# h, q and k made block by block beside row 0 of the scores, with two score banks in that row

## What was changed

The block ahead of the steps is gone. h is still made in chunks of eight tiles, but q and k in blocks of four tiles (512 nodes, one step's worth), and each engine's order is written out: the first two chunks of h, the blocks 0 to 3 and parts of what follows come ahead of row 0, the rest is spread over its steps. Each hand-over lies about one step behind its producer. q and k are scaled straight from their banks; before, ScalarE first copied them to SBUF (L315). The subtraction that makes the low float16 part goes from VectorE to GpSimd. Since six of eight banks then serve h, q, k, their transposes and the support sum, row 0 has two score banks in place of four, and a step makes its tiles two by two. The temporaries lie in tensors that are used only later. From row 1 on nothing is changed. The diff, cut to its core (the bodies of the functions left out do the operations of before on four or eight tiles):

```diff
@@ -113,7 +113,7 @@
 
-        names = """loaded x_loaded rest_loaded ones_ready setup_chain
+        names = """loaded x_next x_loaded rest_loaded ones_ready setup_chain
...
@@ -141,288 +141,6 @@
-        with ExitStack() as pro:
...
+
+        xt = nb_t[0:D + 1, :, :].rearrange("p b i -> p (b i)")
+        w_sb = w_lin[0:D + 1, 0:D]
+        wqk_sb = w_lin[0:D + 1, D:3 * D]
+        ht = x1[0:D + 1, 0:CH * P]
+        sqh = x1[:, 2 * S:3 * S].rearrange("p (t d) -> p t d", d=D)
+        sqqk = x1[:, 3 * S:4 * S].rearrange("p (t d) -> p t d", d=D)
+        qk32 = [x1[:, (4 + i) * S:(5 + i) * S].rearrange("p (t c d) -> p t c d", c=2, d=D) for i in range(2)]
+        parts16 = [x1[:, (6 + i) * S:(7 + i) * S].bitcast(F16).rearrange("p (t c e d) -> p t c e d", c=2, e=2, d=D)
+                   for i in range(2)]
+        smalls = relu_sum[:, :, :].rearrange("p k t -> p (k t)")
+        sigh, th, vh, uh, fh = (degree[:, i * CH:(i + 1) * CH] for i in range(5))
+        sigqk, uqk, gqk, e2, c2, c2s, *pairs = (
+            smalls[:, i * CH:(i + 1) * CH].rearrange("p (t c) -> p t c", c=2) for i in range(12))
+        tqk, vqk, fqk = pairs[0:2], pairs[2:4], pairs[4:6]
+
+
+        h_bank = [bank[i] for i in (5, 2, 0, 2, 5, 2, 5, 2)]
+        h_before = (None, None, None, 1, 0, 3, 4, 5)
+        lin_qk = [bank[6 + i][:, :].rearrange("p (t c d) -> p t c d", c=2, d=D) for i in range(2)]
+        stacks = bank[3][:, :].bitcast(F16)
+        st_q, st_k = stacks[:, 0:S], stacks[:, S:2 * S]
+
+        def score_bank(s, t):
+
+            return sc[t % 2] if s < NB else sc[t]
...
+            sp.dma_start(xt[:, CH * P:2 * CH * P], x_t[:, CH * P:2 * CH * P]).then_inc(m["x_next"], 16)
+            sp.dma_start(xt[:, 2 * CH * P:N], x_t[:, 2 * CH * P:N]).then_inc(m["x_loaded"], 16)
...
+                    if s == NB and t < 2:
+                        pe.wait_ge(prod_ready[t + 2], s)
+                    score(s, t)
...
+            def linear_h(n):
+                if n == 1:
+                    pe.wait_ge(m["x_next"], 16)
+                if n == 2:
+                    pe.wait_ge(m["x_loaded"], 16)
+                if h_before[n] is not None:
+                    pe.wait_ge(m["h_rows_ready"], h_before[n] + 1)
+                for t in range(CH):
+                    c = (n * CH + t) * P
+                    mm = pe.matmul(h_bank[n][:, t * D:(t + 1) * D], xt[:, c:c + P], w_sb, start=True, stop=True)
+                mm.then_inc(m["lin_h_ready"], 1)
+
+            def turn_h(n):
+                pe.wait_ge(m["h_ready"], n + 1)
+                for i in range(CH // 2):
+                    t = n * CH + 2 * i
+                    mm = pe.transpose(h_bank[n][:, i * P:(i + 1) * P],
+                                      h[:, t:t + 2, :].rearrange("p t d -> p (t d)"), ident[:, :])
+                mm.then_inc(m["h_t_ready"], 1)
+
+            def linear_qk(j):
+                pe.wait_ge(m["h_rows_ready"], j // 2 + 1)
+                if j >= 2:
+                    pe.wait_ge(m["qk_ready"], j - 1)
+                for t in range(T):
+                    c = (j % 2 * T + t) * P
+                    mm = pe.matmul(bank[6 + j % 2][:, t * P:(t + 1) * P], ht[:, c:c + P], wqk_sb,
+                                   start=True, stop=True)
+                mm.then_inc(m["lin_qk_ready"], 1)
+
+            def turn_qk(j):
+                pe.wait_ge(m["hi_ready"], j + 1)
+                pe.wait_ge(m["lo_ready"], j + 1)
+                if j >= 1:
+                    pe.wait_ge(m["stacks_a"], j)
+                for t in range(T):
+                    for c, st in enumerate((st_q, st_k)):
+                        mm = pe.transpose(st[:, t * P:(t + 1) * P], parts16[j % 2][:, t, c, :, :]
+                                          .rearrange("p c d -> p (c d)"), ident16[:, :])
+                mm.then_inc(m["stack_t_ready"], 1)
...
+            pe.wait_ge(m["loaded"], 16 * 4)
+            pe.wait_ge(m["ones_ready"], 5)
+            linear_h(0)
+            linear_h(1)
+            turn_h(0)
+            linear_qk(0)
+            linear_qk(1)
+            turn_h(1)
+            linear_h(2)
+            linear_qk(2)
+            turn_qk(0)
+            linear_qk(3)
+            turn_qk(1)
+            turn_h(2)
+            linear_h(3)
+            linear_qk(4)
+            for s in range(NB):
+                pe.wait_ge(m["stacks_a"], s + 1)
+                if s == 0:
+                    pe.wait_ge(m["q2_ready"], 1)
+                for t in (0, 1):
+                    if s >= 1:
+                        pe.wait_ge(prod_ready[t + 2], s)
+                    score(s, t)
                 if s >= 1:
                     support(s - 1)
-                    if is_lower(s - 1):
-                        neighbours(s - 1)
+                for t in (2, 3):
+                    pe.wait_ge(prod_ready[t - 2], s + 1)
+                    score(s, t)
+                if s + 2 < NB:
+                    turn_qk(s + 2)
+                if s + 5 < NB:
+                    linear_qk(s + 5)
+                if s % 2 == 0 and s // 2 + 3 < NCH:
+                    turn_h(s // 2 + 3)
+                if s % 2 == 0 and s // 2 + 4 < NCH:
+                    linear_h(s // 2 + 4)
+            for s in range(NB, STEPS):
+                scores(s)
+                support(s - 1)
+                if is_lower(s - 1):
+                    neighbours(s - 1)
...
+            def square_qk(j):
+                act.wait_ge(m["lin_qk_ready"], j + 1)
+                if j >= 1:
+                    act.wait_ge(m["ratio_qk_ready"], j)
+                act.activation(sigqk, lin_qk[j % 2][:, :, :, 0], ACT.Sigmoid)
+                act.activation(sqqk, bank[6 + j % 2][:, :].rearrange("p (t d) -> p t d", d=D), ACT.Square)\
+                    .then_inc(m["sig_qk_ready"], 1)
...
+            act.wait_ge(m["loaded"], 16 * 4)
+            act.activation(ex[:, 0:3], sc_in[:, ES:ESK + 1], ACT.Exp).then_inc(m["exps_ready"], 1)
+            square_h(0)
+            square_h(1)
+            rows_h(0)
+            square_qk(0)
+            square_qk(1)
+            rows_h(1)
+            high(0)
+            square_h(2)
+            high(1)
+            square_qk(2)
+            stack(0)
+            square_qk(3)
+            stack(1)
+            rows_h(2)
+            high(2)
+            square_h(3)
+            for s in range(NB):
+                attention(s, (0, 1))
+                if s + 4 < NB:
+                    square_qk(s + 4)
+                if s % 2 == 1 and (s + 7) // 2 < NCH:
+                    square_h((s + 7) // 2)
+                attention(s, (2, 3))
+                if s + 2 < NB:
+                    stack(s + 2)
+                if s + 3 < NB:
+                    high(s + 3)
+                if s % 2 == 0 and s // 2 + 3 < NCH:
+                    rows_h(s // 2 + 3)
+            for s in range(NB, STEPS):
+                attention(s)
...
+            def ratio_qk(j):
+                t, v = tqk[j % 2], vqk[j % 2]
+                dve.wait_ge(m["sig_qk_ready"], j + 1)
+                if j >= 1:
+                    dve.wait_ge(m["ratio_qk_ready"], j)
+                if j >= 2:
+                    dve.wait_ge(m["factor_qk_ready"], j - 1)
+                    dve.wait_ge(m["qk_ready"], j - 1)
+                follow(dve.tensor_tensor(t, sigqk, e2, ALU.mult))
+                follow(dve.tensor_scalar(t, t, 1.1, None, ALU.add))
+                follow(dve.tensor_reduce(uqk.rearrange("p t c -> p (t c)"), sqqk[:, :, 1:D], AX.X, ALU.add))
+                follow(dve.tensor_scalar(uqk, uqk, 1e-8, None, ALU.max))
+                dve.reciprocal(uqk, uqk)
+                follow(dve.tensor_tensor(v, t, t, ALU.mult))
+                dve.scalar_tensor_tensor(out=v, in0=v, scalar=-1.0, in1=uqk, op0=ALU.add, op1=ALU.mult)\
+                    .then_inc(m["ratio_qk_ready"], 1)
+
+            def scale_qk(j):
+                dve.wait_ge(m["factor_qk_ready"], j + 1)
+                if j >= 1:
+                    dve.wait_ge(m["qk_ready"], j)
+                if j >= 2:
+                    dve.wait_ge(m["hi_ready"], j - 1)
+                    dve.wait_ge(m["lo_ready"], j - 1)
+                follow(dve.tensor_tensor(gqk, fqk[j % 2], c2, ALU.mult))
+                dve.tensor_tensor(qk32[j % 2][:, :, :, 1:D], lin_qk[j % 2][:, :, :, 1:D],
+                                  gqk.unsqueeze(3).to_broadcast([P, T, 2, D - 1]), ALU.mult)
+                dve.tensor_tensor(qk32[j % 2][:, :, :, 0], tqk[j % 2], c2s, ALU.mult).then_inc(m["qk_ready"], 1)
...
+            constants()
+            ratio_h(0)
+            scale_h(0)
+            ratio_h(1)
+            scale_h(1)
+            ratio_qk(0)
+            ratio_qk(1)
+            scale_qk(0)
+            scale_qk(1)
+            ratio_h(2)
+            swap_queries(0)
+            ratio_qk(2)
+            scale_h(2)
+            ratio_qk(3)
+            scale_qk(2)
+            ratio_h(3)
+            for s in range(NB):
```

(182 more changed lines are left out.)

264 lines of the change are left out of this document (3 added, 261 removed).

## What the kernel has to compute

```python
def lorentz_linear(x, W, b, scale):
    h = x @ W.T + b
    time = jax.nn.sigmoid(h[:, :1]) * jnp.exp(scale) + 1.1
    xn = h[:, 1:]
    sq = jnp.clip(jnp.sum(xn * xn, axis=-1, keepdims=True), 1e-08, None)
    s = (time * time - 1.0) / sq
    return jnp.concatenate([time, xn * jnp.sqrt(s)], axis=-1)
# layer 0
h = lorentz_linear(x, W, b, scale)
q = lorentz_linear(h, Wq, bq, scale_q)
k = lorentz_linear(h, Wk, bk, scale_k)
qm = jnp.concatenate([-q[:, :1], q[:, 1:]], axis=-1)
att = adj * jax.nn.sigmoid((2.0 + 2.0 * (qm @ k.T)) / att_scale + att_bias)
support = att @ h
inner = -support[:, :1] ** 2 + jnp.sum(support[:, 1:] ** 2, axis=-1, keepdims=True)
out0 = support / jnp.sqrt(jnp.clip(jnp.abs(-inner), 1e-08, None))
x = layernorm(x + out0)
# layer 1
deg = jnp.clip(jnp.sum(adj, axis=1, keepdims=True) + 1.0, 1.0, None)
z = jnp.concatenate([x, (adj @ x + x) / deg], axis=1) @ W1 + b1
out = jax.nn.relu(z)
x = layernorm(x + out / jnp.maximum(jnp.linalg.norm(out, axis=1, keepdims=True), 1e-12))
```

## Where the time went without the edit

| what | value |
|---|---|
| measured time, median of 3 | 1512.16 us (1511.58 to 1512.43) |
| the profiled execution's own time | 1512.5 us |
| its span | 1510.7 us |
| TensorE matmul busy | 1455.9 us (96%) |
| VectorE / ScalarE / GpSimd busy | 882.6 / 849.1 / 291.4 us |
| chain that ended last | TensorE 89%, VectorE 3% |
| sigmoid of a score tile (L698) | x1024, mean 749 ns over the kernel |
| product with a tile of the square (L735) | x1024, mean 689 ns |
| first adjacency square asked for after the first ten | at 110.65 us |
| support of row 0 saved (L650) | at 165.0 us |

### One profiled run, no edit

The page is one execution under the profiler, slowest core; times in us unless marked ns, Lnnn a source line. Parts: engine busy times, 40 slices in busy tenths (PEclk is TensorE's granted clock), DMA queues, the critical chain, the costliest instruction groups (busy, mean ns, idle before and its releaser), DMA issues.

```text
span 1510.7 us, 23658 instructions
## 1 busy us (share of the span) xinstructions
PE 1455.9 (96%) x9056; PEld 638.0 (42%) x9056; DVE 882.6 (58%) x1568; ACT 849.1 (56%) x1530; POOL 291.4 (19%) x657
## 2 busy tenths in 40 slices
PE   5969999999999999999999999999999999999994
PEld 5944444444444444444443434333333333333342
DVE  3757777676666656555564645545455454545377
ACT  3668777676665656555554545445444344434267
POOL 3530203022030303020020302003021030030257
PEclk9659999999999999999999999999999999999997
DMA  9008879697787868687776878678777777777881
GB/s 310 39 12 307 295 262 334 270 315 286 278 318 268 323 241 354 244 340 264 306 284 263 348 271 348 248 280 321 296 308 279 271 311 286 309 293 291 322 360 43
DMA packets 61769, 419.15 MB, mean 277 GB/s; under 512 B 7061, under 2 KB 11350, under 8 KB 11415
## 3 DMA queue, kind: packets, MB, share of 16 engines
q1 hardware_dynamic: 61656, 417.64, 72.5%
HBM read 415.52 MB, written 2.10 MB: 276 GB/s over the span
## 4 chain that ended last, share of the span: by engine, by line
PE 89%; DVE 3%; ACT 0%; issue 0%; POOLq 0%; POOL 0%
PE bank L546 29%; PE bank L533 15%; PE bank L536 15%; PE bank L571 14%; PE bank L558 14%; PE bank L580 1%; DVE h L771 1%; PE bank L594 1%; DVE neighbour_t L745 0%; PE bank L588 0%; DVE q_row_swapped L780 0%; DVE x_of_row L781 0%; DVE product L787 0%; DVE k_stack L779 0%; ACT k_stack L691 0%
## 5 line engine op out<-in xcount | busy, mean ns | idle before, releaser
L698 ACT ACTIVATE bank<-bank,score_constants 128x512 f32<-128x512 f32 x1024 | 706.6, 749 | 550.4 <-PE bank L536 549.9
L735 DVE TENSOR_TENSOR product<-bank,adjacency_ring 128x512 f32<-128x512 f32 x1024 | 665.2, 689 | 288.0 <-ACT bank L698 287.2
L546 PE MATMUL bank<-product,h 128*64 128x512 f32 x2048 | 482.2, 592 | 0.0
L533 PE MATMUL bank<-q_stack,k_stack 128*64 128x512 f16 x2048 | 394.8, 381 | 2.6 <-PEq L182 2.6
L536 PE MATMUL bank<-q_row_swapped,k_stack 128*64 128x512 f16 x2048 | 394.0, 380 | 0.0
L745 DVE TENSOR_TENSOR neighbour_t<-bank,neighbour_t 128x512 f32<-128x512 f32 x136 | 94.0, 691 | 284.3 <-PE bank L571 284.3
L571 PE MATMUL bank<-adjacency_ring,one_and_x 128*64 128x512 f32 x1088 | 255.1, 593 | 0.0
L546 PEld LDWEIGHTS bank<-product,h 128*64 128x64 f32 x2048 | 144.6, 137 | 193.0 <-issue 148.0
L558 PE MATMUL bank<-adjacency_ring,one_and_x 128*64 128x512 f32 x960 | 225.9, 592 | 0.0
L845 POOL TENSOR_TENSOR work_a<-support_nat 128x256 f32<-128x256 f32 x16 | 9.8, 614 | 1052.7 <-ACT support_nat L658 1052.7
L536 PEld LDWEIGHTS bank<-q_row_swapped,k_stack 128*64 128x64 f16 x2048 | 117.5, 110 | 144.7 <-issue 67.1
(11 more groups left out here) (118 smaller groups left out, 660.6 us busy)
## 6 DMA issues: line engine op xcount, KB each, us to landing
adjacency_ring<-adj_sq SPq DMA_DIRECT2D x392, 1024.0 KB, 6.9
x_of_row<-x_nat SPq DMA_DIRECT2D x16, 128.0 KB, 4.5
x<-product SPq DMA_DIRECT2D x16, 128.0 KB, 1.7
neighbour_t<-x_t SPq DMA_DIRECT2D x1, 1820.0 KB
neighbour_t<-x_t SPq DMA_DIRECT2D x1, 260.0 KB
w_rows_sb<-w_rows SPq DMA_DIRECT2D x1, 193.0 KB, 13.6
wqk_sb<-wqk_t SPq DMA_DIRECT2D x1, 32.5 KB
w_sb<-w_t SPq DMA_DIRECT2D x1, 16.2 KB
```

What stands on the lines that cost most here:

```text
L533: pe.matmul(sc[t][o:o + D, :], kst[:, c + o:c + o + D], q1[:, i * S:(i + 1) * S], start=True, stop=False)
L546: mm = pe.matmul(acc_sup[o:o + D, :], h[:, j * T + t, :], prod[s % 2][:, t, :], start=k == 0 and t < 2, stop=k == NB - 1 and t >= 2)
L698: act.activation(sc[t][:, :], sc[t][:, :], ACT.Sigmoid, bias=cst[:, 6:7], scale=cst[:, 5:6]).then_inc(att_ready[t], 1)
L735: dve.tensor_tensor(prod[s % 2][:, t, :], sc[t][:, :], ring[:, slot(n), t, :], ALU.mult)\
```

## Measured

The kernel now needs 0.5% less time.

The kernel after took 1504.67 us (median of 4 executions, 1503.16 to 1505.33) beside 1512.29 us for the kernel before (median of 4). The ratio is 0.995, 95% interval 0.9935 to 0.9964: 7.6 us less, where 7 us less was forecast. The profiled execution took 1505.33 us, its span is 1503.5 us.

What follows compares the result with a forecast made beforehand. TensorE was taken to bound the kernel. Row 0 would end near 151 us in place of 163, 12 us earlier; less 5 us for the clock, the sum is -7 us: 1505 us, range 1487 to 1533.

Steps and rivals of the forecast that it cites:

- first scores: Start of row 0 in the changed kernel: after two chunks and parts of the third, at about 41 us.
- The frame: Whole kernel: everything behind row 0 stays as it is, so the change is worth what the end of row 0 moves.
- first eight steps, full clock: Early steps of row 0, changed kernel: VectorE work of 7.1 us, with waits 8 us each, 64 us in all.
- loss by the half clock: Row 0, changed kernel: light work between dense work costs TensorE some of the full clock, 5 us taken off the gain.
- four steps with q and k: Row 0, changed kernel, after the first eight steps: four steps with q and k alone at 6.5 us, 26 us.
- last four steps: End of row 0, changed kernel: two banks pass scores, sigmoid and product around, 2 * 2.4 us a step, 20 us.
- row 1 starts, kernel after: End of row 0, changed kernel: near 151 us before 5 us for the clock, 156 us with it.
- row 1 starts, kernel before: End of row 0, kernel before: 105.5 + 16 * 3.44 + 2.5, near 163 us, with the first step's half clock.
- small operations: VectorE in each early step of row 0: small operations around products, scaling and reduction, 1.9 us of the 7.1 us.
- a lump of waits: VectorE in each early step of row 0: unnamed waits that take its 7.1 us of work to 8 us.
- The feared case: Row 0: half clock through most of it, ending near 181 us, 1530 us; slower by over 0.2% had chance 0.33.

## Afterwards

### Why the prediction was right, and which of its terms were off

**The main cause.** The kernel is faster because most of the making of h, q and k runs beside row 0. Row 0's first scores start at 39.0 us in place of 105.5, 66.5 us earlier, and 59.1 us of that are given back, as row 0 takes 115.0 us in place of 55.9. With the overlap alone taken out, the rest of the change left in, the kernel took 1533.5 us: 21.7 us more than the kernel before measured beside it, and 28.8 more than the changed kernel. Block-wise making, the low part on GpSimd and the missing copy are together no gain without it.

The 59.1 us went into the steps, each of which took 3.44 us before. The first eight hold 32.4 us more at the full clock (two of them take 14.97 us in place of 6.88), the half clock in four of them adds 6.7, the next four steps hold 13.0 more and the last four 7.9; 0.9 us that the slow first step cost before is off.

**The frame held.** The prediction put the whole effect into the end of row 0. Row 1 starts 7.4 us earlier (153.99 against 161.37 us), the time fell by 7.6 us, and from row 1 on both kernels take 1349 us.

**That the sum came out within half a microsecond is luck.** Its terms are off by 0.7 to 4.1 us each, 12 us in all, more than the whole effect, and these errors nearly cancel. The terms, as reckoned and as measured:

| term | reckoned | measured |
|---|---|---|
| first scores | 41 us | 39.0 us |
| first eight steps, full clock | 64 us | 59.9 us |
| loss by the half clock | 5 us | 6.7 us |
| four steps with q and k | 26 us | 26.7 us |
| last four steps | 20 us | 21.6 us |
| row 1 starts, kernel after | 156 us | 154.0 us |
| row 1 starts, kernel before | 163 us | 161.4 us |

The first eight steps end at 105.64 us, 66.6 us after the first scores. The loss by the half clock is taken from pairs of steps: a pair takes 14.97 us at the full clock (48.02 to 62.99), and the fifth to the eighth step, on which the half clock fell, took 36.7 us (68.97 to 105.64), 6.7 us more than two such pairs. Row 0 before was taken 1.6 us too late, because a fixed 2.5 us was added for a slow first step; 105.48 + 16 * 3.44 is 160.5, so only 0.9 us was to be added.

**Step by step.** That VectorE sets the early steps with 7.1 us of work, 8 us with its waits, was half right. At the full clock a step took 7.5 us (15.0 for two), of which VectorE worked for 6.2 and TensorE for 6.5: neither was full, and they waited for each other, VectorE up to 2.71 us for sigmoids whose scores came behind TensorE's product for h. With seven eighths of that product left out, two steps still took 15.1 us, and VectorE was then busy for 40.76 of 45.19 us; so VectorE, held up by GpSimd in each step, was the next bound, right behind. That TensorE fits below 8 us a step only at the full clock: right; in the steps in which the granted clock fell, TensorE was busy for 39.24 of 42.65 us and set them.

**A price of nearly a microsecond went unseen.** The prediction counted small operations and a lump of waits for VectorE. It did not name what the move of the subtraction to GpSimd costs: in the repeating late step of 6.51 us VectorE waits 0.52 us for GpSimd's power, and then its product of 8 elements takes 1.10 us in place of 0.17, ending as GpSimd's subtraction ends. With the subtraction back on VectorE this step took 5.58 us and the kernel 1498.0 us, 6.7 us less than with it on GpSimd, though by my estimate not much over half of that is the hand-over and the rest the clock. With the subtraction left on GpSimd but one step earlier, the kernel took 1496.0 us, most of that gain the clock; the small product took 0.17 us again, another one was held up by 0.45 us, and the step took 6.02. The Trainium skill, page "SBUF — State Buffer", section "Who interferes with whom", says that a VectorE instruction with two SBUF inputs contends with a GpSimd instruction that reads SBUF, and that the port pair the two share is an exclusive lock; the 1.10 us agree.

**The two banks.** The last four steps were reckoned at 2 * 2.4 us and rounded up to 20 us; the last three take 5.04 us each, which is the round of scores, sigmoid and product through two banks. Put into the kernel before alone, two banks cost 26.0 us (1537.7 us), 5.01 us a step. The first of the four still waited for GpSimd and took 6.51 us: that is nearly all of the 1.6 us by which the term was too small.

**The feared case.** Half clock through most of row 0, put at 1530 us, did not come: it fell on some of the steps only, at 6.7 us in all. The case was also priced too low. It took 6.9 us of dense work a step and 5 us of light work in each of the first eleven, and had row 0 end near 181 us; but eleven steps of 11.9 us and five of 6.9 us behind the start at 41 us end at 206 us, which makes 1555 us, outside the stated range of 1487 to 1533. What makes it fall there stays open. Cutting the longest light piece of TensorE's work in two did not remove it (1507.9 us), nor did leaving out seven eighths of it (a granted clock of 0.89 in one pair of steps), and runs of one kernel differ by up to 5 us (1493.57 to 1498.26 us with the subtraction on VectorE). That the spread is due to where the half clock falls was not shown, as each kernel has one trace.

### What to carry to other kernels

When a bound stage is laid beside another, price it by the engine that gets busiest in the mixed step, and by the round through the buffers that are left: here 66.5 us of head start shrank to 7.4, with two engines nearly full (of the 15.0 us of two steps, which took 6.9 before, TensorE worked for 13.0 and VectorE for 12.4) and a two-bank round of 5.0 us a step as the floor. Test such a bound on pairs of steps, not on one: when work was taken out of every second step, the steps between grew from 5.9 to 7.5 us. Work moved from VectorE to GpSimd is not free for VectorE if both read SBUF, and belongs beside an operation that it doesn't hold up: a reduction on VectorE kept its 0.68 us beside the same subtraction that held up a small product by 0.93.

### What the runs showed of the hardware

The granted clock reads 1.00 at the start of every trace here, but the work runs at the speed of the half clock. In the kernel before, sixteen passes of L248 took 3.51 us at 26.82 us and 1.90 us at 45.74 us, both with 1.00 in the windows, and the recorded 0.50 came only after 49 us:

```profile
26.82 3.51 PE L248 MATMUL bank<-w_sb,neighbour_t 65*128 65x64 f32 x16
...
45.74 1.90 PE L248 MATMUL bank<-w_sb,neighbour_t 65*128 65x64 f32 x16
```

So before the first recorded change a duration says more than that column. The Trainium skill, page "TensorE: Matmul & The Clock Gate", section "Seeing it yourself", warns that the clock's trace events were seen to be unreliable.

In these traces light work mostly ran faster beside dense work. The q and k product of four tiles took about 2.0 us each time in the run without overlap, and 1.11 to 1.13 us nine times out of eleven beside the scores in the kernel after. The h product of eight tiles took about 3.5 us in the first, and in the second, beside the scores, 1.90 us twice and 3.51 us twice. This is a part of what the overlap bought. Where the half clock fell, it was lost again: TensorE was then busy for 39.24 of 42.65 us.
